# Two moves at the ends of a recurrent scan: where the first states are copied out, and where one lot's products are kept

**Profile.** How to read it: one execution, slowest core, us unless ns; L and a number is a source line. 1 busy time by engine, 2 the same in 40 slices (tenths; PEclk the granted TensorE clock), 3 DMA queues, 4 the chain that set the end, 5 groups by cost and what they waited for, 6 DMA issues and landing times. The chain is left out here.

```text
span 3036.0 us, 37444 instructions
## 1 busy us (share of the span) xinstructions
PE 2432.3 (80%) x10189; PEld 1069.0 (35%) x10280; DVE 2186.8 (72%) x5994; ACT 1693.0 (56%) x3069; POOL 1013.6 (33%) x979
## 2 busy tenths in 40 slices
PE   6666378875769999769999989967878888868887
PEld 2222266763343444323333333322331111224443
DVE  6999589994676665555555556658659999667776
ACT  3344354442646666451121238855569999777775
POOL 0222489981144555140000024400020000038886
PEclk8777567677879999889999989989988999989999
DMA  3112575515265666431101113300031111001110
GB/s 127 56 56 70 129 137 108 109 25 140 75 189 119 130 130 111 120 106 30 32 26 32 32 33 96 88 8 0 0 104 42 45 45 45 22 30 37 38 41 25
DMA packets 295846, 211.39 MB, mean 70 GB/s; under 512 B 155320, under 2 KB 263784, under 8 KB 295144
## 3 DMA queue, kind: packets, MB, share of 16 engines
q1 hardware_dynamic: 257696, 191.80, 24.3%
q0 software_dynamic: 19712, 14.96, 3.8%
q10 hardware_dynamic: 18256, 2.52, 0.5%
HBM read 136.18 MB, written 62.52 MB: 65 GB/s over the span
## 5 line engine op out<-in xcount | busy, mean ns | idle before, releaser
L3106 ACT ACTIVATE ca_pw<-ca_ps,ca_mx 128x512 f32<-128x512 f32 x512 | 342.7, 934 | 9.0 <-DVE ca_mx L3142 9.0
L2980 DVE CUSTOM_DVE_ANT_0 mx_sums<-mx_ps,w_w2f 128x512 f32<-128x512 f32 (+3 forms) x512 | 220.3, 486 | 156.1 <-PE mx_ps L2958 156.1
L3142 DVE TENSOR_REDUCE ca_mx<-ca_ps 128x1 f32<-128x512 f32 x512 | 311.0, 673 | 1.2 <-PE ca_ps L3072 1.2
L2937 PE MATMUL gm_ps<-gm_h,w_w2f 128*128 128x512 f32 x512 | 245.4, 612 | 0.0
L3106 ACT ACTIVATION_READ_ACCUMULATOR ca_pw<-ca_ps,ca_mx 128x1 f32 x512 | 232.3, 454 | 0.0
L3072 PE MATMUL ca_ps<-qs,ks 128*128 128x512 bf16 x482 | 167.2, 395 | 53.3 <-ACT ca_pw L3106 35.8
L2668 ACT ACTIVATE ta_pw<-ta_ps,w_cst 128x1280 f32<-128x1280 f32 x128 | 167.9, 1322 | 35.9 <-PE ta_ps L2549 35.8
L3012 ACT ACTIVATE gm_h<-gm_ps,w_w2f 128x512 f32<-128x512 f32 x64 | 44.0, 687 | 253.2 <-PE gm_ps L2937 253.2
L2387 ACT ACTIVATE at_pw<-at_ps 128x1280 f32<-128x1280 f32 x128 | 154.8, 1236 | 29.1 <-PE at_ps L2352 29.1
L2807 DVE TENSOR_TENSOR ta_pw<-ta_pw,w_cst 128x384 f32<-128x384 f32 x128 | 70.6, 552 | 134.1 <-ACT ta_pw L2668 132.3
L2714 POOL DMA_INDIRECT Acc<-XN,f_idx x64 | 104.3, 1630 | 156.3 <-DVE XN L2778 141.7
(11 more groups left out here) (575 smaller groups left out, 6315.3 us busy)
## 6 DMA issues: line engine op xcount, KB each, us to landing
Pd<-s_p SPq DMA_DIRECT2D x48, 384.0 KB, 3.0
ex_w<-e_w SPq DMA_DIRECT2D x48, 256.0 KB
Qd<-rp_q SPq DMA_DIRECT2D x4, 2048.0 KB, 9.6
ss_ellb<-Rd SPq DMA_DIRECT2D x32, 256.0 KB, 3.4
ta_qs<-Pd SPq DMA_DIRECT2D x32, 192.0 KB
ta_ks<-Pd SPq DMA_DIRECT2D x32, 192.0 KB
Pd<-cs_p SPq DMA_DIRECT2D x16, 384.0 KB, 2.5
GX<-Qd SPq DMA_DIRECT2D x44, 128.0 KB
```

Of the source, the lines that this page charges most:

```text
L2937: last = pe.matmul(mps[:, f, :], W(("h1", "h2")[n - 2])[:, j * 512 + f * 128:j * 512 + (f + 1) * 128], src[:, j, :], start=(j == 0), stop= ...
L2980: last = v.tensor_tensor_reduce(out=sums[:, u, at:at + n], in0=ps[:, u, at:at + n], in1=K["w2f"]("down")[:, T - n:T], scale=-1.0, scalar=3 ...
L3106: act.activation(pw[:, h % BUF, jk, :], ps[:, (h * NB + jk) % BANKS, :], ACT.Exp, bias=mx[:, h % H, jk:jk + 1], accum_out=z[:, h % H, jk:j ...
L3142: v.tensor_reduce(mx[:, h % H, jk:jk + 1], ps[:, q % BANKS, :], AX.X, ALU.max, negate=True).then_inc(S["top"], 1)
```

**Old kernel.**

- median of three runs: 3037.22 us (3034.86 to 3043.27)
- the profiled execution, its time: 3037.76 us
- its span: 3036.0 us
- its mean granted TensorE clock: 0.884 of full speed
- the phase in it: about 348 to 717 us, with the barriers to 720.8

**Computes.**

```python
def step(S, inp):                    # the scan, for every head
    r_, w_, k_, v_, kk_, b_ = inp
    sab = einsum('bhvk,bhk->bhv', S, kk_)
    S = S * exp(w_)[:, :, None, :] + sab[..., None] * b_[:, :, None, :] + v_[..., None] * k_[:, :, None, :]
    y = einsum('bhvk,bhk->bhv', S, r_)
    return (S, y)
...
vals, idx = top_k(logits.T, cap)     # the experts: 48, cap 128
w = softmax(vals, axis=-1)
xg = xf[idx]
h = gelu(einsum('ecd,esdm->ecsm', xg, W1) + b1[:, None], approximate=False)
y = einsum('ecsm,esmk->ecsk', h, W2) + b2[:, None]
out = zeros_like(xf).at[idx.reshape(-1)].add(y.reshape(-1, D) * w.reshape(-1, 1))
```

**Modification.** ACT copies the first bank's states (`copy_out(0, 0)`) between `experts_in(0)` and `experts_out(0)`; in the loop it is left out for n = 0. Lot 14's products (LOTS - 2) go into `aside`, a buffer in the part of SX where lots' inputs land (columns 0 to 2047); they wait for `laid[0]` >= 8, the last laying-out from that part (lot 13), instead of lot 13's sums. All other lots use `prod` as before, and lot 15's products wait for `yo` >= 14, which is lot 13's sums, instead of lot 14's; DVE's product of lot 15 likewise.

```diff
+        aside = K["SX"][:, 0:2 * HP * N * N].rearrange("p (k e m v) -> p k e m v", k=N, e=2, v=N)
+
+        def products(n):
+            return aside if n == LOTS - 2 else prod
+
+        def turned(n, e, rows):
+
+            return products(n)[:, :, e, rows].rearrange("p k m v -> p m v k")
...
             def output(n, e, rows=ALL):
                 g.wait_ge(Y["hist"], 2 * n + (1 if rows == LOW else 2))
-                g.wait_ge(Y["yo"], n)
-                g.tensor_tensor(turned(e, rows), hist[:, n % 2, rows], by_r(n, e, rows), ALU.mult).then_inc(Y["out"], 1)
+                if n == LOTS - 2:
+                    g.wait_ge(S["laid"][0], LOTS // 2)
+                else:
+                    g.wait_ge(Y["yo"], min(n, LOTS - 2))
+                g.tensor_tensor(turned(n, e, rows), hist[:, n % 2, rows], by_r(n, e, rows), ALU.mult).then_inc(Y["out"], 1)
...
-                    last = pe.matmul(yo.rearrange("p (e m v) -> p e m v", e=2, v=N)[:, :, rows], cst("ident"), prod[:, k, :, rows],
+                    last = pe.matmul(yo.rearrange("p (e m v) -> p e m v", e=2, v=N)[:, :, rows], cst("ident"), products(n)[:, k, :, rows],
...
             v.wait_ge(Y["hist"], 2 * LOTS)
-            v.wait_ge(Y["yo"], LOTS - 1)
-            v.tensor_tensor(turned(1, HIGH), hist[:, (LOTS - 1) % 2, HIGH], by_r(LOTS - 1, 1, HIGH), ALU.mult).then_inc(Y["late"], 1)
+            v.wait_ge(Y["yo"], LOTS - 2)
+            v.tensor_tensor(turned(LOTS - 1, 1, HIGH), hist[:, (LOTS - 1) % 2, HIGH], by_r(LOTS - 1, 1, HIGH), ALU.mult).then_inc(Y["late"], 1)
...
             experts_in(0)
+            copy_out(0, 0)
             experts_out(0)
...
-                copy_out(n, 0)
+                if n:
+                    copy_out(n, 0)
```

More of the change, by code:

```diff
@@ L521, in given_sums @@
             return run[:, n % 2, 2:2 * HP + 1:2, :, :, 1]
-        def turned(e, rows):
-            return prod[:, :, e, rows].rearrange("p k m v -> p m v k")
+        aside = K["SX"][:, 0:2 * HP * N * N].rearrange("p (k e m v) -> p k e m v", k=N, e=2, v=N)
[3 more added lines that the diff above has]
+            return products(n)[:, :, e, rows].rearrange("p k m v -> p m v k")
         def by_r(n, e, rows):
```

**Forecast.** The experts' chain (ACT, PE) runs without DVE, which follows its copies; POOL ends the phase. Gains of 7.65 us (lot 14's products) and 0.1 (first copy) sum to 7.7: median 3029.5 us, range 3024.5 to 3034.5.

**After the run.** Change in run time: -0.25%.

| | before | after |
|---|---|---|
| median | 3037.22 us | 3030.78 us |
| lowest, highest of 19 runs each | 3029.55, 3043.27 | 3025.36, 3033.17 |
| profiled execution, its time | 3037.76 us | 3027.18 us |
| its span | 3036.0 us | 3025.4 us |

The ratio is 0.9975, with an interval of 0.9968 to 0.9982: 7.6 us of 3037 (5.5 to 9.7). The two medians alone are 6.4 us apart, which lies inside that interval. The gain is less than the 0.3% that the prediction named as the bound of what can be told, but with 19 runs of each the interval leaves 1 out. The median of after stands 1.3 us above the 3029.5 predicted.

A forecast was written before the change was run, and what follows sets the result against it.

The forecast's parts named there:

- Part 1, cost of the copy: Scan's start on ACT: the 0.61 us copy fits into ACT's wait for PE, 0.25 us to spare, costing nothing.
- Part 1, gain: Step 16 loses its 9.66 us wait, steps 24 and 32 wait 5.6 and 3.9; gain 0.1 us (0 to 0.61).
- The rival that DVE keeps its lead: Scan: later copies come earlier too, so 9.5 us more stay won, 3020 us; chance 0.08.
- Part 2, the path to the last add: Phase's end: lot 14's products at 686.55, last copy 697.65, last add at 700.5 instead of 708.15, 7.65 us earlier.
- The sums: PE at the phase's end: lot 14's sums take 5.25 us and the last sums 2.84.
- The rival had the sums run at the lower clock: PE's end sums all at their longest, the phase ending 2.7 us later than before, 3040 us; chance 0.05.
- The two products side by side: Lot 15's high products on POOL and DVE start together; POOL's takes 1.94 us, DVE's 1.21.
- a full block of 2.48: Upper bound for POOL's high product under an exclusive lock with DVE, 1.27 + 1.21 us; gain then 7.1.
- The drain, and the next phase: POOL's drain takes 5.61 us from 704.0, ends the phase at 709.6; the next phase moves up whole.
- given back: Rival: the next phase starts on something not ready earlier, so the time stays 3037 us; chance 0.07.
- the chance of 0.70: Chance given to a measured change within 0.3% (9.1 us); faster by more was 0.08 plus 0.19, slower 0.03.
- the 9.8 of a short drain: Phase's end: were POOL's drain short, ACT would end the phase at 707.4 and the gain be 9.8 us.

The follow-up runs named there:

- start_only: The kernel before with only the first state copy moved up, products staying in one buffer; 3037.95 us, ratio 0.9994 to before.
- copies_ahead: The kernel after with every state copy one place earlier in ACT's order; 3025.53 us, ratio 0.9959 to before.
- end_only: The kernel after with the first copy back where it was, only lot 14's products moved; 3030.19 us, ratio 0.9972 to before.
- product_after: The kernel after, but DVE's high product of lot 15 waits until POOL's high product is done; 3032.98 us (one run).
- both: The kernel after with every state copy one place earlier on ACT and POOL's last three adds moved ahead; 3021.39 us, ratio 0.9948 to before.
- adds_first: The kernel after with two of POOL's last adds ahead of lot 14's products, the third ahead of lot 15's; 3025.79 us, ratio 0.9962 to before.
- more_fetches: The kernel after with 32 more indirect fetches, read by nobody, ahead of the scan; the execution took 3137.15 us.

**Why the prediction was right.**

**Part 1, cost of the copy: as predicted.** The result behind it stands at 373.70, before at 373.72. The cover left over was 0.54 us, not 0.25: the copy started at 372.56, 0.30 ahead of the latest time that I had allowed.

**Part 1, gain: as predicted.** 5.41 and 3.62 us of waiting at steps 24 and 32 against 5.6 and 3.9, and step 240 at the same time. start_only says it in time: ratio 0.9994. The rival that DVE keeps its lead falls in this change. copies_ahead shows what would have been needed, every copy earlier and not the first alone, and what that lead buys.

**Part 2, the path to the last add: as predicted, with two terms off that lay beside it.** Products at 686.43 (predicted 686.55), last copy at 697.62 (697.65), last add at 700.44 (700.5). The second add went out at 696.20, not at 695.7, and POOL still had to wait for the copy. end_only has the gain without part 1.

**The sums: the term that was mis-sized.** I put lot 14's sums at 5.25 us and the last at 2.84, their lengths of before. They took 3.72 and 2.50. The windows over lot 14's sums, first before, then after:

```profile
695.20:700.60 5.40, 5.25 (x16) 4.04 (x16) 2.36 (x16) 0.01 (x1) 1.64 (x2) 0.70 0.14 12
```

```profile
691.10:695.00 3.90, 3.72 (x16) 2.96 (x16) 3.90 (x27) 0.06 (x1) 3.75 (x4) 1.00 0.67 83
```

Before, PE came to them from 4.87 us of idle time and was granted 0.70 of its speed; now it comes 0.81 us behind lot 13's sums and has the whole 2.4 GHz. It did not show in the time: ACT had kept lot 14's sums by 695.55 and waited 2.06 for DVE, and the last store, 0.4 earlier than predicted, is not what the phase ended on. The rival had the sums run at the lower clock; lot 14's ran at the higher one.

**The two products side by side: the size nearly as taken, the reading of it open.** POOL's took 1.99 against the 1.94 that I took from the one row of before, DVE's 1.03 against 1.21. I read the row's 0.67 as nearer to partial overlap than to a full block of 2.48. But 2.48 counts the whole of DVE's product, and in that row DVE's had begun some 0.25 us ahead of POOL's (701.66 and 701.9 in the earlier trace rows). With DVE's 1.03 a full block in after makes 2.30 at the most, 0.3 us more than was measured; if POOL ends 1.01 behind DVE, as in that row, it makes 1.99 (699.28 + 1.01 - 698.30). So product_after does not exclude a block. The row could be carried over because DVE began first in before and in after, which I did not argue; in the run both, with POOL first, DVE's was the longer one. That the number held is in part luck.

**The drain, and the next phase: as predicted.** 5.61 us from 703.9, and the first load 7.67 us earlier against a sum of 7.7. The gain was not given back. The prediction kept 5.61 because it was the row of this queue; adds_first and both show that the 5.6 us are counted from POOL's last work and not from the last add, and more_fetches that they do not go with the number of transfers; what sets them stays open.

**The numbers.** The effect, 7.6 us by the ratio and 6.4 by the medians, stands against a sum of 7.7; the median lies within the range, and 0.25% within the 0.3% that had the chance of 0.70. The forecast's upper bound of 10.3 us was given without its terms: the 9.8 of a short drain and the 0.61 of part 1 make 10.4.

**What to carry to other kernels.**

An engine that waits longest is not the bound if it waits for a chain that does not wait for it: a copy moved to the front shifted 9.7 us of waiting to the next two places, and only moving all of them gained 3. At a phase's end, look for a product kept back by the buffer ahead of it, and follow the end on every engine: POOL's drain ended the phase in before and after, ACT's wait for its last store in adds_first and both. Measure such an end from an event that the change cannot move; here that left 0.3 us between kernels that differ in nothing there, where absolute times differed by over 2.

**What the runs showed of the hardware.**

- POOL's drain at the phase's end ended 5.61 to 5.67 us behind its last work or its last wait in after, adds_first and both, although the last add had been issued 3.5 to 7.2 us before it began; with 32 transfers more it took 5.61 again. In the phase of line 2059, without indirect transfers, it ended within 0.1 us of POOL's last product. Why 5.6, and why 7.56 in the later phase, stays open.
- Of an fp32 product on POOL (1.27 us alone) and one on DVE (1.03 alone), side by side, one is lengthened: POOL's to 1.99 in after, where DVE's began 0.05 us ahead, and DVE's to 4.16 in the run both, where it began while POOL ran three in a row.
- The same 16 sums took 5.25 us at a granted 0.70 after 4.87 us of idle time, and 3.72 at 1.00 after 0.81. Four layings-out of 3.66 us more on ACT lengthened the chain by 4.3 us each on average (17.2 / 4), with PE's clock in the first of these lots at 0.64 in place of 0.76.
